# Attention output on 64x32 tiles, residual in four quadrants, and a last layer laid out by field, in a recommender kernel

## What was changed

The residual is computed as four products of 64x64 tiles with half the columns each, into two banks (one for each parity of a pair of pairs), directly behind the queries and keys, so its wait for the cleared output now stands ahead of the values. The product of probabilities and values contracts over 64 rows (two pairs) at a time: 32 matmuls of 52 columns on 64x32 tiles replace 16 of 104 columns on 128x32 tiles. In the second bank the two examples of a pair change halves, and a second `pick` matrix undoes that at the end. ScalarE's last-layer output is written by field, so the final product reads contiguous columns. The bank of the final products is given up: they share the bank of the dense network, and the second layer of that network stands one slot later. ScalarE clears the embeddings before the output instead of after it, and GpSimd copies the dense network's inputs two chunks at a time.

```diff
-L2_SLOT, ATT_SLOT, FINAL_SLOT, SIGMOID_SLOT = 0, 2, 3, 4
+L2_SLOT, ATT_SLOT, FINAL_SLOT, SIGMOID_SLOT = 1, 2, 3, 4
...
-        x_end = sb("x_end", [PE_ROWS, PAIRS, FIELDS])
+        x_end = sb("x_end", [PE_ROWS, FIELDS, PAIRS])
...
-        pt_bd = [sb(f"pt_bd{i}", [PE_ROWS, 4, QUADS * BLOCKS, FP]) for i in range(BDSLOTS)]
+        pt_bd = [sb(f"pt_bd{i}", [PE_ROWS, 2, QUADS * BLOCKS, FP]) for i in range(BDSLOTS)]
...
-        q_ps, k_ps, v_ps, s_ps, o_ps, t_ps, d_ps, f_ps = (
-            bank(n) for n in ("q_ps", "k_ps", "v_ps", "s_ps", "o_ps", "t_ps", "d_ps", "f_ps"))
+        q_ps, k_ps, v_ps, s_ps, t_ps, d_ps = (bank(n) for n in ("q_ps", "k_ps", "v_ps", "s_ps", "t_ps", "d_ps"))
+        o_ps = ctx.enter_context(nc.psum_tensor("o_ps", [PE_ROWS, 2, 512], fp32))
...
+        def side(pairs, r):
+            return pairs.rearrange("p (g r a) f -> p g r a f", g=QUADS, r=2)[:, :, r, :, 0:FIELDS]
...
                     last.then_inc(qk_done, 1)
+                u, n, there = unit(it, s)
+                if there:
+                    l, c = divmod(u, CHUNKS)
+                    wait(pe, x_ready, n)
+                    pe.sem_inc(pe_cleared, 1)
+                    for r in range(2):
+                        for e in range(2):
+                            rows_of = halves[e ^ r]
+                            pe.matmul(o_ps[halves[e], r, 0:SIDE].rearrange("p (g a f) -> p g a f", g=QUADS, a=2),
+                                      w_qkr[rows_of, l, 2, :], side(source(l, c)[rows_of, :, :], r),
+                                      start=True, stop=False, skip_group_check=True)
...
-                u, n, there = unit(it, s)
-                if there:
-                    l, c = divmod(u, CHUNKS)
-                    wait(pe, x_ready, n)
-                    pe.matmul(o_ps[:, 0:COLS], w_att[:, l, 1, :], source(l, c)[:, :, 0:FIELDS], start=True, stop=False,
-                              skip_group_check=True)
...
-                        last = pe.matmul(f_ps[FP * j:FP * j + FP, EXAMPLES:EXAMPLES + PAIRS], ow_att_sb[:, f, :], x_end[:, :, f],
+                        last = pe.matmul(d_ps[FP * j:FP * j + FP, EXAMPLES:EXAMPLES + PAIRS], ow_att_sb[:, f, :], x_end[:, f, :],
...
                     for g in range(QUADS):
                         for b in range(BLOCKS):
-                            last = pe.matmul(o_ps[FP * b:FP * b + FP, g * QCOLS:(g + 1) * QCOLS],
-                                             v_sb[u % VSLOTS][:, g, HD * b:HD * b + HD],
-                                             pt_bd[u % BDSLOTS][:, :, g * BLOCKS + b, 0:FIELDS], start=False, stop=True,
-                                             skip_group_check=True)
+                            for r in range(2):
+                                of = b ^ (HEADS * r)
+                                last = pe.matmul(o_ps[FP * b:FP * b + FP, r, 2 * g * FIELDS:2 * (g + 1) * FIELDS],
+                                                 v_sb[u % VSLOTS][halves[r], g, HD * of:HD * of + HD],
+                                                 pt_bd[u % BDSLOTS][halves[r], :, g * BLOCKS + of, 0:FIELDS],
+                                                 start=False, stop=True, skip_group_check=True)
...
-                        to = x_end[:, c * CHUNK:(c + 1) * CHUNK, :]
-                    act.activation(to, o_ps[:, 0:COLS].rearrange("p (n f) -> p n f", f=FIELDS), ACT.Relu).then_inc(x_ready, 1)
+                        to = x_end[:, :, c * CHUNK:(c + 1) * CHUNK].rearrange("p f n -> p n f")
+                    act.activation(to.rearrange("p (g r a) f -> p g r a f", g=QUADS, r=2),
+                                   o_ps[:, :, 0:SIDE].rearrange("p r (g a f) -> p g r a f", g=QUADS, a=2),
+                                   ACT.Relu).then_inc(x_ready, 1)
```

More of the change, by code:

```diff
@@ L24 @@
 TOKENS = PAIRS * FIELDS
+SIDE = COLS // 2
 CYCLE = PE_ROWS * FIELDS // 256
@@ L62, in sem @@
             return ctx.enter_context(nc.semaphore(name))
-        w_att = sb("w_att", [PE_ROWS, LAYERS, 2, PE_ROWS])
-        w_qk = sb("w_qk", [PE_ROWS, LAYERS, PE_ROWS])
+        w_v = sb("w_v", [PE_ROWS, LAYERS, PE_ROWS])
+        w_qkr = sb("w_qkr", [PE_ROWS, LAYERS, 3, EMB])
         w1_emb = sb("w1_emb", [PE_ROWS, TWINS, HIDDEN1])
@@ L76, in interacting_attention_recommender @@
         lb_sb = sb("lb_sb", [2, 1])
-        pick = sb("pick", [PE_ROWS, 2])
+        pick = sb("pick", [PE_ROWS, 2, 2])
         ident = sb("ident", [PE_ROWS, PE_ROWS])
@@ L107, in interacting_attention_recommender @@
         result = sb("result", [2, PAIRS])
-        q_ps, k_ps, v_ps, s_ps, o_ps, t_ps, d_ps, f_ps = (
-            bank(n) for n in ("q_ps", "k_ps", "v_ps", "s_ps", "o_ps", "t_ps", "d_ps", "f_ps"))
+        q_ps, k_ps, v_ps, s_ps, t_ps, d_ps = (bank(n) for n in ("q_ps", "k_ps", "v_ps", "s_ps", "t_ps", "d_ps"))
+        o_ps = ctx.enter_context(nc.psum_tensor("o_ps", [PE_ROWS, 2, 512], fp32))
+        main_at = EXAMPLES + PAIRS
         w_zeroed = sem("w_zeroed")
@@ L204, in _ @@
             for half in halves:
-                for kind, w in enumerate((wq, wk)):
-                    sp.dma_start(w_qk[half, :, halves[kind]], w.rearrange("l f o -> f l o")).then_inc(att_w_loaded, 16)
+                for kind, w in enumerate((wq, wk, wr)):
+                    sp.dma_start(w_qkr[half, :, kind, :], w.rearrange("l f o -> f l o")).then_inc(att_w_loaded, 16)
             sp.wait_ge(w_zeroed, 3)
             for half in halves:
-                for kind, w in enumerate((wv, wr)):
-                    sp.dma_start(w_att[half, :, kind, half], w.rearrange("l f o -> f l o")).then_inc(att_w_loaded, 16)
+                sp.dma_start(w_v[half, :, half], wv.rearrange("l f o -> f l o")).then_inc(att_w_loaded, 16)
             for e, half in enumerate(halves):
@@ L233, in slot @@
                         part = slice(FP * a, FP * a + FP)
-                        sp.dma_start(pt_bd[u % BDSLOTS][part, a, :, :], pt_sb[u % 2][part, :, :]).then_inc(landed, 16)
+                        sp.dma_start(pt_bd[u % BDSLOTS][part, a % 2, :, :], pt_sb[u % 2][part, :, :]).then_inc(landed, 16)
                 i, there = turn(it, s, back=1)
@@ L251, in _ @@
         def _(pool):
-            pool.memset(w_att[:, :, :, :], 0.0).then_inc(w_zeroed, 1)
+            pool.memset(w_v[:, :, :], 0.0).then_inc(w_zeroed, 1)
             pool.memset(ow_dnn_sb[:, :, :], 0.0).then_inc(w_zeroed, 1)
@@ L265, in twins_of @@
                 pool.sem_inc(cleared, 1)
-                for c in range(CHUNKS):
-                    wait(pool, x0_ready, it * CHUNKS + (c + 1))
+                for c in range(0, CHUNKS, 2):
+                    wait(pool, x0_ready, it * CHUNKS + (c + 2))
                     pool.sem_inc(cleared, 1)
                     for e in range(2):
-                        twins = x0[halves[e], c, :, 0:FIELDS].rearrange("p n (i t) -> p t i n", t=2)
+                        twins = x0[halves[e], c:c + 2, :, 0:FIELDS].rearrange("p c n (i t) -> p t i (c n)", t=2)
                         for t in range(2):
-                            pool.tensor_copy(x_dnn[halves[t], :, e, c, :], twins[:, t, :, :]).then_inc(x_dnn_ready, 1)
-                            pool.wait_ge(x_dnn_ready, it * CHUNKS * 4 + (4 * c + 2 * e + t + 1))
+                            pool.tensor_copy(x_dnn[halves[t], :, e, c:c + 2, :].rearrange("p i c n -> p i (c n)"),
+                                             twins[:, t, :, :]).then_inc(x_dnn_ready, 1)
+                            pool.wait_ge(x_dnn_ready, it * CHUNKS * 2 + (2 * c + 2 * e + t + 1))
                             pool.sem_inc(cleared, 1)
@@ L338, in slot @@
                     for e in range(2):
-                        pe.matmul(q_ps[halves[e], 0:COLS], w_qk[halves[e], l, 0:EMB], src[halves[e], :, 0:FIELDS],
+                        pe.matmul(q_ps[halves[e], 0:COLS], w_qkr[halves[e], l, 0, :], src[halves[e], :, 0:FIELDS],
                                   start=True, stop=True)
-                        last = pe.matmul(k_ps[halves[e], 0:COLS], w_qk[halves[1 - e], l, EMB:], src[halves[1 - e], :, 0:FIELDS],
+                        last = pe.matmul(k_ps[halves[e], 0:COLS], w_qkr[halves[1 - e], l, 1, :], src[halves[1 - e], :, 0:FIELDS],
                                          start=True, stop=True)
                     last.then_inc(qk_done, 1)
+                u, n, there = unit(it, s)
[9 more added lines that the diff above has]
+                                      start=True, stop=False, skip_group_check=True)
                 u, n, there = unit(it, s + VALUE)
@@ L352, in slot @@
                         last = pe.matmul(v_ps[:, g * PE_ROWS:(g + 1) * PE_ROWS], src[:, 4 * g:4 * g + 4, :],
-                                         w_att[:, l, 0, :], start=True, stop=True)
+                                         w_v[:, l, :], start=True, stop=True)
                     last.then_inc(v_done, 1)
-                u, n, there = unit(it, s)
-                if there:
-                    l, c = divmod(u, CHUNKS)
```

(41 more changed lines are left out.)

## The program it belongs to

```python
emb = emb_tables[arange(26), sparse_idx]
att = emb
for l in range(3):
    q, k, v = (split_heads(att @ W[l]) for W in (Wq, Wk, Wv))
    attn = softmax(einsum('hbik,hbjk->hbij', q, k))
    att = relu(merge_heads(einsum('hbij,hbjd->hbid', attn, v)) + att @ Wres[l])
h = relu(concat(dense, emb) @ dnn_W1 + dnn_b1)
h = relu(h @ dnn_W2 + dnn_b2)
return sigmoid(relu(X @ lin_W + lin_b) + concat(att, h) @ out_W)
```

## Where the time went without the edit

| | |
|---|---|
| median of three runs | 8444.18 us |
| profiled execution, its own time | 8431.77 us |
| its span | 8429.9 us |
| TensorE matmul, busy | 8090.8 us (96%) |
| ScalarE, busy | 5815.7 us (69%) |
| VectorE, busy | 5670.8 us (67%) |
| GpSimd, busy | 4357.9 us (52%) |
| granted TensorE clock, mean | 0.970 |

### Profiler output for the unedited kernel

One profiled execution on the slowest core, in us unless ns is written; L12 is line 12 of the kernel. 1 busy time (PEld: TensorE's weight loads), 2 busy tenths in 40 slices (PEclk: granted clock), 3 DMA queues, 4 the chain that ended last, 5 costly groups with the idle time before them and its releaser, 6 DMA issues.

```text
span 8429.9 us, 339120 instructions
## 1 busy us (share of the span) xinstructions
PE 8090.8 (96%) x135808; PEld 5583.3 (66%) x135808; DVE 5670.8 (67%) x10961; ACT 5815.7 (69%) x11649; POOL 4357.9 (52%) x5449
## 2 busy tenths in 40 slices
PE   7999999999999999999999999999999999999999
PEld 4666666666666666666666666666666666666666
DVE  5666666666666666666666666666666666666666
ACT  5676676676666766676666676676666766767666
POOL 7554555545555555455554455555545555455550
PEclk9999999999999999999999999999999999999999
DMA  3222222222222222222222222222222222222222
GB/s 77 61 65 62 63 67 62 65 65 62 66 63 63 66 62 66 64 63 66 62 65 64 62 67 62 63 66 62 66 64 62 66 63 65 64 62 67 61 63 52
DMA packets 411009, 538.89 MB, mean 64 GB/s; under 512 B 155241, under 2 KB 159798, under 8 KB 409654
## 3 DMA queue, kind: packets, MB, share of 16 engines
q1 hardware_dynamic: 303286, 409.64, 17.8%
q0 software_dynamic: 106496, 109.26, 7.4%
HBM read 115.58 MB, written 0.07 MB: 14 GB/s over the span
## 4 chain that ended last, share of the span: by engine, by line
PE 94%; issue 3%; POOL 2%; ACT 0%; DMA 0%; POOLq 0%; DVE 0%; SPq 0%
PE v_ps L352 20%; PE s_ps L431 15%; PE q_ps L339 15%; PE o_ps L443 13%; PE o_ps L362 13%; PE d_ps L381 8%; PE f_ps L405 3%; PE t_ps L315 3%; POOL rows L291 2%; PE d_ps L384 1%; PE f_ps L396 1%; PE k_ps L341 1%; POOL x_dnn L272 0%; PE f_ps L416 0%; ACT x L502 0%
## 5 line engine op out<-in xcount | busy, mean ns | idle before, releaser
L291 POOL DMA_INDIRECT rows<-in_table,idx_now x3328 | 3166.6, 951 | 3309.6 <-PE t_ps L315 2393.8
L573 DVE TENSOR_REDUCE row_max<-s_ps 128x16 f32<-128x416 f32 x1536 | 908.1, 591 | 2453.5 <-PE s_ps L431 2404.2
L471 ACT ACTIVATE k_bd<-k_ps 32x416 f32<-32x416 f32 x4608 | 2341.8, 508 | 53.6
L352 PEld LDWEIGHTS v_ps<-w_att,x 128*128 128x128 f32 x12288 | 1542.3, 196 | 1113.1 <-issue 1113.1
L352 PE MATMUL v_ps<-w_att,x 128*128 128x128 f32 x12288 | 1859.5, 295 | 59.0 <-issue 59.0
L339 PE MATMUL q_ps<-x,w_qk 64*64 64x416 f32 x6144 | 1461.2, 549 | 210.5 <-issue 210.2
L272 POOL COPY x_dnn<-x 64x208 f32<-64x208 f32 x2048 | 1171.7, 572 | 613.3 <-POOL x_dnn L272 397.2
L431 PEld LDWEIGHTS s_ps<-k_bd,q_sb 128*32 128x32 f32 x49152 | 1103.9, 110 | 547.7 <-issue 526.5
L431 PE MATMUL s_ps<-k_bd,q_sb 128*32 128x104 f32 x49152 | 1462.9, 258 | 0.0
L341 PE MATMUL k_ps<-x,w_qk 64*64 64x416 f32 x6144 | 1461.5, 549 | 0.0
L443 PE MATMUL o_ps<-pt_bd,v_sb 128*32 128x104 f32 x49152 | 1406.3, 253 | 0.0
(11 more groups left out here) (50 smaller groups left out, 5131.7 us busy)
## 6 DMA issues: line engine op xcount, KB each, us to landing
pt_bd<-pt_sb SPq DMA_DIRECT2D x6144, 64.0 KB
rows<-in_table,idx_now POOLq DMA_INDIRECT x3328
x_all<-in_xt SPq DMA_DIRECT2D x64, 39.0 KB
idx_all<-in_idx SPq DMA_DIRECT2D x1, 1664.0 KB, 7.4
w_emb<-in_w SPq DMA_DIRECT2D x2, 832.0 KB
out<-result SPq DMA_DIRECT2D x64, 1.0 KB
w_sb<-in_w SPq DMA_DIRECT2D x1, 128.0 KB
w_qk<-in_wq SPq DMA_DIRECT2D x2, 48.0 KB, 6.3
```

The source lines that it names most:

```text
L291: pool.indirect_dma_start(out=rows[:, g, halves[e]], out_offset=None, in_=table, in_offset=bass.IndirectOffsetOnAxis(ap=idx_now[:, at:at + ...
L352: last = pe.matmul(v_ps[:, g * PE_ROWS:(g + 1) * PE_ROWS], src[:, 4 * g:4 * g + 4, :], w_att[:, l, 0, :], start=True, stop=True)
L471: last = act.activation(to, keys, ACT.Copy)
```

## On the chip

Change in run time: +0.84%.

The changed kernel takes 8513.47 us (median of four runs, 8510.15 to 8533.97), beside 8446.95 us for the kernel before: a ratio of 1.0084, 95% interval 1.0066 to 1.0101. It is slower by 0.8%; 7700 us was forecast.

The account below looks back on a forecast made before the run. TensorE was taken to bound the kernel (busy 96%, 94% of the chain of waits). Savings of 550 us (residual), 250 (product) and 125 (last layer), gross 925, less 175 charged, net 750, gave 7700 us, range 7480 to 8000.

Parts of the forecast that it names:

- The step that failed: Product of probabilities and values: 64 records at 7 ns, 0.45 us, plus 0.1 us, saving 0.16 us per unit, 250 us.
- four query and key records: Timeline starts between 4005.34 and 4005.36, a few ns apart, from which 7 ns per record of the product was taken.
- the 0.1 us of the forecast: Product of probabilities and values: an estimate for the extra change of tiling against the scores, per unit.
- The residual: Residual product, 1096 us or 0.71 us per unit: four quadrants stream half the columns, so about half goes, 550 us.
- The last layer by field: Last layer's product, 253 us: contiguous columns instead of strided ones (273 against 440 ns) let half go, 125 us.
- The charge for ScalarE and VectorE in light slots: Loss from ScalarE's and VectorE's own work and the earlier output evacuation: 0.3 us in nine of 24 units, 175 us.
- The 4.32 us given for the nine: Time that nine light slots of 24 take now, beside 3.8 and 3.7 us of ScalarE's and VectorE's own work.
- The way to the other side that I named: Product: doubled matmuls at 29 ns a record double the stage, 1150 us more against 675 saved, 8920 us; slower 0.07.

## Afterwards

### Why the prediction was wrong

The forecast was a gain of 750 us, and the kernel became 0.8% slower. **The main cause is the product of probabilities and values: on 64x32 tiles it streams half the columns but needs twice the instructions. That brought the stage from 0.83 only to 0.75 us, and it put 0.11 us onto the scores ahead of it and pauses of 0.2 to 1.0 us into more than half of its slots.** With the new product, its two banks and the smaller rearrangements, but the old residual and last layer, the kernel took 8619 us beside 8450, 169 us more. Adding the residual in quadrants took it to 8441, 178 us less. Adding the last layer by field took it to 8513, 72 us more. The three sum to the measured 64 us.

Against the forecast the product is 419 us off (250 saved, 169 lost), the residual 372 (550 forecast, 178 measured) and the last layer 197 (125 saved, 72 lost); 175 us that were charged for other engines stand against that. The split holds for this order: neither the residual nor the layout by field was run with the old product.

1. **The step that failed: the product priced at 64 records of 7 ns, 0.45 us, and 0.1 us for the change of tiling.** It was to save 250 us; the runs showed 0.75 us for the 64 records and 0.11 us for the change of tiling, with pauses on top. I read the spacing from four query and key records, the start of a burst. In the product, too, the first 33 records come that fast (5 ns). Then come pauses of 96 and 46 ns, and the rest come two per 17 ns, although with half of the matmuls left out 32 records take 167 ns: the columns allow the faster pace, and something behind the 33rd record does not. That it is the handing out of instructions fits this, but no run shows it by itself. From first to last weight load it is 571 ns, against 645 before, and to the next stage 0.75 us against 0.83. The change of tiling ahead of it costs 0.11 us, seen at the scores (0.74 to 0.85 us); the 0.1 us of the forecast came from no row and was right by luck. So without pauses, scores and product together take 1.60 us against 1.57: halved streaming, no gain.

2. **The pauses, which I had not counted.** Ten of 24 slots lose a further 0.2 to 0.3 us inside the product, and the slots ahead of the loop's end up to 1.0 us each: 5.5 us per iteration, some 350 us, the largest part of the 6.8 us per iteration by which scores and product became longer in the changed kernel (2.7 of 4.6 us with the product alone). The same count of matmuls on the old 128x32 tiles took 8503 us, as long as on the new ones, with the pauses at about the same records; with half of the matmuls left out, the product took 0.35 us and 0.8 us of pauses were left in it per iteration. So they come with the count of instructions and not with the tiles. Near the loop's end they lie at one and the same place of every block of 256 instructions, and end about 1.4 us behind the landing of a packet of 16.4 KB of instructions, as a late fetch would have it; no run changed the fetch alone. The 0.2 us pauses keep to a record and not to a place in the block, and their cause is open.

   The Trainium skill says that an engine fetches its instructions in blocks of 16 KiB, 256 instructions, while it executes, and that the cost of this is mostly hidden (Runtime: NRT & Kernel Launch, Instruction fetch mechanics). The trace agrees on the blocks (27.20 MB in 1660 packets). On the hiding it does not, if the pauses of up to 1.0 us at one place of each block are late fetches, as argued above.

3. **The residual.** The forecast halved it, 550 us. The mechanism held and the size did not: from the residual's start to that of the next stage the time went from 0.70 to 0.79 us down to 0.51, 5.7 us per iteration or 363 us. Beside the kernel with the new product alone, 178 us remained in the time: per iteration, 2.0 us of the gain went to the product, which holds more and longer pauses there, and 0.7 to the values.

4. **The last layer by field.** The forecast gain of 125 us on TensorE came (3.35 to 1.37 us per iteration, 127 us). The other side of the layout I had missed: ScalarE writes it with a stride of 512 bytes, and its evacuation rose from 517 to 893 ns. The residual, moved ahead of the values, now waits for that evacuation in eight of 24 slots; queries, keys and the wait behind them take 3.2 us more per iteration than with the layout by pair. Net, the layout costs 72 us.

5. **The charge for ScalarE and VectorE in light slots**, 0.3 us in nine slots, 175 us, fell where I had not put it. The 4.32 us given for the nine is one slot of the timeline; of the nine slots without the first dense layer and the transposes, three take 4.21 us and the rest 4.38 to 8.3. Two light slots behind the loop's end got shorter (4.21 to 3.90 and 4.07 us). The loss sits in the eight slots that write the last layer, all longer, four of them by 0.4 to 0.7 us (5.51 to 5.89, 6.12 and 6.19 us, 5.86 to 6.51), and in the two ahead of the loop's end (4.21 to 4.90 and 7.66 to 9.00 us).

6. **The way to the other side that I named** was right in kind: doubling the matmuls undoes the halving of their columns. Its price, 29 ns a record, was too high: a record costs 9 ns (571 over 63). (By those 29 ns, 32 more records are 0.93 us and not the 0.75 of its sum, so its 8920 us did not follow from it either.)

The granted clock is no cause of the loss; it hid a part of it. Its mean is 0.970 before and 0.976 after: the stretch at 1.2 GHz behind the jump back to the loop's start lasts 7.8 us per iteration before and 6.4 after, and the slot in it takes 8.3 and 6.3 us.

On the change of tiling, the Trainium skill says that changing the mode drains the engine (TensorEngine Tiling (Array Packing), Tiling Modes, Key Properties). The trace agrees with that: the scores take 0.74 us to the product's start when the product has their tiling, 0.85 when it has not.

### What to carry to other kernels

Before halving the columns of many small matmuls by finer tiles, divide the stage's time by its records: here 32 took 0.83 us and 64 took 0.75, and the change of tiling and the pauses took back more than that. Take the price of a record from a stage as long as the one you plan, not from the first few of a burst: here the pace broke behind the 33rd. When a layout turns a strided read into a strided write, ask which engine now waits for the writer, and reorder the consumer only after that.

### What the runs showed of the hardware

- TensorE waits about 4 us in every iteration behind the jump back to the start of the loop (4.13 us in the timeline after, with "issue" as the reason). Most of it is no part of the change: the kernel before has a sum of 210.2 us of such waits ahead of its queries, the kernel after 243.4. In this wait or just behind it the granted clock falls from 2.4 to 1.2 GHz, and it rises again 6.4 us later in the mean (7.8 before).
- A float32 evacuation of 416 columns by ScalarE takes 517 ns into contiguous numbers and 893 ns into numbers 512 bytes apart.
- A matmul of 128 columns on 128x32 tiles takes 274 ns where the moving columns are contiguous and 441 where they lie 104 bytes apart.
